# A message-passing layer on one core: two of the 25 gathers of each chunk are replaced by single-column copies out of a table held in SBUF, and by row fetches

**Profiler page.** One profiled execution on the slowest core, in us unless ns is written; L12 is line 12 of the kernel. 1 busy time (PEld: TensorE's weight loads), 2 busy tenths in 40 slices (PEclk: granted clock), 3 DMA queues, 4 the chain that ended last, 5 costly groups with the idle time before them and its releaser, 6 DMA issues.

```text
span 3925.3 us, 49055 instructions
## 1 busy us (share of the span) xinstructions
PE 2294.0 (58%) x13733; PEld 2220.8 (57%) x13733; DVE 1136.9 (29%) x3460; ACT 698.7 (18%) x1852; POOL 2949.6 (75%) x3133
## 2 busy tenths in 40 slices
PE   5856555555565555555555556555555555555555
PEld 5855555555555555555555555555555555555554
DVE  6422222222222222222322222222222222222222
ACT  5211111111111111111111111111111111111111
POOL 7777777777777777777777777777777777777775
PEclk8555555555555555555555555555555555555555
DMA  6332222232222223222222322222232222223222
GB/s 162 69 58 54 54 54 54 54 61 57 54 54 54 54 54 61 56 54 54 54 54 54 62 56 54 54 54 54 54 62 55 54 54 54 54 54 62 56 54 42
DMA packets 172671, 228.08 MB, mean 58 GB/s; under 512 B 112523, under 2 KB 112523, under 8 KB 164526
## 3 DMA queue, kind: packets, MB, share of 16 engines
q0 software_dynamic: 100000, 102.60, 14.4%
q1 hardware_dynamic: 58596, 121.06, 14.3%
q10 hardware_dynamic: 14058, 4.23, 0.9%
HBM read 218.05 MB, written 9.60 MB: 58 GB/s over the span
## 4 chain that ended last, share of the span: by engine, by line
POOL 72%; issue 24%; PE 1%; POOLq 1%; ACT 0%; DVE 0%; DMA 0%; DVEq 0%; ACTq 0%
POOL G L371 71%; POOL raw L371 1%; POOLq L393 1%; PE ps L901 0%; POOLq L394 0%; PE ps L888 0%; PE ps L855 0%; POOLq L401 0%; ACT acc L464 0%; DMA raw<-x,idx 0%; PE ps L866 0%; DVE raw L622 0%; ACT x_sb L538 0%; DMA G<-message_table,idx 0%; DMA idx<-src_t 0%
## 5 line engine op out<-in xcount | busy, mean ns | idle before, releaser
L371 POOL DMA_INDIRECT G<-message_table,idx x3075 | 2901.3, 944 | 937.2 <-issue 936.9
L901 PE MATMUL ps<-W_edge,ea 65*128 65x64 f32 x6250 | 1456.0, 420 | 1186.5 <-DMA ea<-edge_t 1185.6
L901 PEld LDWEIGHTS ps<-W_edge,ea 65*128 65x128 f32 x6250 | 1396.5, 331 | 1208.5 <-issue 1207.9
L888 PE MATMUL ps<-hot,S 128*65 128x32 f32 x6250 | 796.7, 295 | 379.7 <-DVE S L706 379.0
L888 PEld LDWEIGHTS ps<-hot,S 128*65 128x65 f32 x6250 | 751.3, 230 | 424.7 <-DVE S L706 424.5
L501 ACT ACTIVATE E<-Z,ln_alpha 128x320 f32<-128x320 f32 x625 | 350.8, 561 | 3175.0 <-DVE Z L704 3175.0
L704 DVE TENSOR_TENSOR Z<-G,ps 128x320 f32<-128x320 f32 x615 | 299.9, 488 | 1844.6 <-DMA G<-message_table,idx 1063.4
L706 DVE SCALAR_TENSOR_TENSOR S<-E,ps 128x320 f32<-128x320 f32 x625 | 304.9, 488 | 607.0 <-ACT ps L502 607.0
L502 ACT ACTIVATE ps<-Z 128x320 f32<-128x320 f32 x625 | 263.1, 421 | 0.0
L697 DVE TENSOR_TENSOR hot<-ps,dstl 128x160 f32<-128x160 f32 x625 | 201.2, 322 | 29.5 <-issue 25.5
L689 DVE TENSOR_TENSOR acc<-acc,ps 65x32 f32 x625 | 114.8, 184 | 227.5 <-issue 225.8
(11 more groups left out here) (88 smaller groups left out, 515.0 us busy)
## 6 DMA issues: line engine op xcount, KB each, us to landing
ea<-edge_t SPq DMA_DIRECT2D x125, 800.0 KB, 6.6
G<-message_table,idx POOLq DMA_INDIRECT x3075, 2.4
hx<-normed SPq DMA_DIRECT2D x125, 25.0 KB
hx<-x SPq DMA_DIRECT2D x125, 25.0 KB
out<-o_st ACTq DMA_DIRECT2D x125, 25.0 KB
idx<-src_t SPq DMA_DIRECT2D x125, 12.5 KB, 1.8
dstl<-dst_t SPq DMA_DIRECT2D x1, 1562.5 KB, 13.9
x_sb<-x SPq DMA_DIRECT2D x2, 672.0 KB
```

Source lines behind the costliest of these rows:

```text
L371: pool.indirect_dma_start(dst_rows, None, table, bass.IndirectOffsetOnAxis(idx[par][:, tile:tile + 1], 0)).then_inc(signal, 16)
L888: last = mm(agg_ps((par + q + 1) % 2), S[:, pq, t, :], hot[:, pq, t, :], start=(t == 0), stop=(t == GT - 1))
L901: last = mm(z_ps(slot)[:, t * D:(t + 1) * D], ea[par][0:D + 1, e0:e0 + TILE], W_edge[:, :], start=True, stop=True)
```

**Starting point.**

| | before |
|---|---|
| time, median of 3 runs | 3929.06 us (3926.49 to 3929.23) |
| the profiled execution: its time / its span | 3927.14 us / 3925.3 us |
| TensorE busy | 2294.0 us (58%) |
| VectorE busy | 1136.9 us (29%), 3460 instructions |
| ScalarE busy | 698.7 us (18%), 1852 instructions |
| GpSimd busy | 2949.6 us (75%), 3133 instructions |
| granted TensorE clock, mean | 0.508 |

**Reference program.**

```python
h = jnp.maximum(_layernorm(x, axis=-1), 0.0)              # x: 12500 x 64, float32
row, col = edge_index[0], edge_index[1]                   # src, dst: 400000 edges, sorted by dst
out = jnp.concatenate([h[row], edge_attr], axis=1)        # edge_attr: 400000 x 64
out = jax.nn.selu(out @ W1a + b1a) @ W1b + b1b
summed = jax.ops.segment_sum(out, col, num_segments=12500)
counts = jax.ops.segment_sum(ones, col, num_segments=12500)
mean = summed / jnp.maximum(counts, 1.0)[:, None]
g = jnp.concatenate([h, mean, u[batch]], axis=1)          # batch: all zeros
return x + jax.nn.selu(g @ W2a + b2a) @ W2b + b2b
```

**Change tried.** Tiles (2, 4) and (4, 4) of each chunk from chunk 2 on (group, tile in the group) lose their gathers. For 208 of their 256 edges the normalised feature column is taken from `pairs`, a new SBUF table: the transposed h of the prologue, node 2k in partitions 0 to 63 and node 2k + 1 in 64 to 127 of column k. One instruction copies one column of 128 values into PSUM, at an address loaded from a list into a register: 88 by VectorE (as a reduction over one element), 120 by ScalarE, in five turns among the work on the chunk ahead. VectorE then multiplies both parts by 0/1 masks, to keep one half of each column, into `cols`, and TensorE adds `cols` @ W1a[0:64] to the edge products of those two tiles (W_dup holds the weight twice). The other 48 edges are fetched by SyncE, one DMA for each table row, at an address from a register. Lists and masks of all chunks are computed in the prologue, kept in HBM and loaded chunk by chunk. The window addresses of acc are also made once; the two PSUM windows of the sums become one, and TensorE waits one group later for it. `pairs` and `acc` are placed first in SBUF, and some buffers share space.

```diff
+LEFT_TILES = ((2, 4), (4, 4))
+LEFT = len(LEFT_TILES) * TILE
+ROWS = 48
+ROWS_AT = LEFT - ROWS
+DVE_COLS = range(0, 88)
+ACT_COLS = range(88, ROWS_AT)
+DVE_TURNS = (20, 16, 16, 16, 20)
+ACT_TURNS = (24, 24, 24, 24, 24)
...
+GATHERS = [GT - sum(g == q for g, _ in LEFT_TILES) for q in range(CG)]
...
+        pairs = sb("pairs", [128, NODES // 2])
+        acc = sb("acc", [128, ACC_COLS])
...
-        def agg_ps(par):
-            return ps[0:D + 1, 2 + par, 0:WIN]
+        agg_ps = ps[0:D + 1, 2, 0:WIN]
...
+        dve_ps = ps[:, 5, BANK - len(DVE_COLS):BANK]
+        act_ps = ps[:, 3, 0:len(ACT_COLS)]
...
+        def held_at(address, start, n, size=1):
+
+            index = (address - start).with_bounds(min_val=0, max_val=4 * (n - size), guaranteed_mod_val=0, out_of_modulus=4)
+            return bass.ds(index // 4, size)
...
+            def load_lists(c, par):
+                sp.dma_start(pair[par][:, :], pair_dram[bass.ds(c, 1), :]).then_inc(list_in[par], 16)
+                for j in range(2):
+                    sp.dma_start(half[j * D:(j + 1) * D, par, 0:ROWS_AT],
+                                 half_dram[j, bass.ds(c, 1), 0:ROWS_AT].broadcast_to((D, ROWS_AT))
+                                 ).then_inc(list_in[par], 16)
...
+            def fetch_rows(par):
+                s = par * CG + LEFT_TILES[-1][0]
+                t = LEFT_TILES[-1][1]
+                for r0 in range(0, ROWS, 16):
+                    _, listed = nc.values_load_multi_w_load_instructions(
+                        row[par][0:1, r0:r0 + 16], [mybir.EngineType.SP], min_val=0, max_val=NODES - 1,
+                        skip_runtime_bounds_check_because="src holds rows of x")
+                    for r, value in enumerate(listed):
+                        e = TILE - ROWS + r0 + r
+                        sp.dma_start(G[e:e + 1, s, t * D:(t + 1) * D], P_dram[bass.ds(value, 1), :]
+                                     ).then_inc(row_in[par], 16)
...
-            def step(c, par, n, waits=True, next_idx=True):
-
-                if next_idx:
-                    if waits:
-
-                        sp.wait_ge(g_in[(1 - par) * CG + CG - 1], n * (16 * GT))
-                    load_idx(c + 1, 1 - par)
+            def step(c, par, n, lists, waits=True, next_idx=True, next_lists=True, next_rows=True):
                 sp.wait_ge(z_ok, (c - 1) * CG)
                 load_edges(c, par)
                 if waits:
                     sp.wait_ge(nd.o, c - 2)
                 load_nodes(c - 2, par, hx_in[par])
+                if next_lists:
+                    if waits:
+                        sp.wait_ge(cols_ok, c - 2)
+                        sp.sem_inc(rows_step, 1)
+                    load_lists(c + 1, 1 - par)
+                if next_idx:
+                    if waits:
+                        sp.wait_ge(g_in[(1 - par) * CG + CG - 1], n * (16 * LAST_GATHERS))
+                        sp.sem_inc(rows_step, 1)
+                    load_idx(c + 1, 1 - par)
+                sp.wait_ge(row_list_in[par], lists * 16)
+                sp.sem_inc(rows_step, 1)
+                if waits:
+                    sp.wait_ge(zg_ok, c * CG + (LEFT_TILES[-1][0] + 1 - RING))
+                    sp.sem_inc(rows_step, 1)
+                fetch_rows(par)
+                if next_rows:
+                    load_row_list(c + 2, par)
...
                     for t in range(GT):
-                        gather(G[:, s, t * D:(t + 1) * D], P_dram, par, q * GT + t, g_in[s])
+                        if (q, t) not in LEFT_TILES:
+                            gather(G[:, s, t * D:(t + 1) * D], P_dram, par, q * GT + t, g_in[s])
...
+            def fill(par, q):
+                at = sum(ACT_TURNS[:q])
+                for e0, n in runs(ACT_COLS[at:at + ACT_TURNS[q]]):
+                    _, listed = nc.values_load_multi_w_load_instructions(
+                        pair[par][0:1, e0:e0 + n], [mybir.EngineType.Activation], min_val=PAIRS_AT,
+                        max_val=PAIRS_AT + 2 * NODES - 4, skip_runtime_bounds_check_because="made from src, which holds rows of x")
+                    for e, value in zip(range(e0, e0 + n), listed):
+                        k = e - ACT_COLS[0]
+                        last = nc.scalar.copy(act_ps[:, k:k + 1], pairs[:, held_at(value, PAIRS_AT, NODES // 2)])
+                if q == CG - 1:
+                    last.then_inc(act_filled, 1)
...
                 nc.scalar.activation(E[:, slot, :], Z[:, slot, :], ACT.Exp, bias=ln_alpha[:, :])
                 nc.scalar.activation(relu_ps(slot), Z[:, slot, :], ACT.Relu).then_inc(er_ok, 1)
+                if fills:
+                    fill(1 - par, q)
...
+            def fill(par, q):
+                at = sum(DVE_TURNS[:q])
+                for e0, n in runs(DVE_COLS[at:at + DVE_TURNS[q]]):
+                    _, listed = nc.values_load_multi_w_load_instructions(
+                        pair[par][0:1, e0:e0 + n], [mybir.EngineType.DVE], min_val=PAIRS_AT,
+                        max_val=PAIRS_AT + 2 * NODES - 4, skip_runtime_bounds_check_because="made from src, which holds rows of x")
+                    for e, value in zip(range(e0, e0 + n), listed):
+                        k = e - DVE_COLS[0]
+                        last = nc.vector.tensor_reduce(out=dve_ps[:, k:k + 1], in_=pairs[:, held_at(value, PAIRS_AT, NODES // 2)],
+                                                       op=ALU.add, axis=AX.X)
+                if q == CG - 1:
+                    last.then_inc(dve_filled, 1)
+
+            def choose_halves(c, par):
+
+                dve.wait_ge(dve_filled, c - 1)
+                at = slice(DVE_COLS[0], DVE_COLS[-1] + 1)
+                nc.vector.tensor_tensor(cols[:, par, at], dve_ps, half[:, par, at], ALU.mult)
+                dve.wait_ge(act_filled, c - 1)
+                at = slice(ACT_COLS[0], ACT_COLS[-1] + 1)
+                nc.vector.tensor_tensor(cols[:, par, at], act_ps, half[:, par, at], ALU.mult).then_inc(cols_ok, 1)
+
+            def add_window(g, at):
+
                 dve.wait_ge(agg_ok, g + 1)
-                window = acc[0:D + 1, bass.ds(base, WIN)]
-                nc.vector.tensor_tensor(window, window, agg_ps(par), ALU.add).then_inc(acc_ok, 1)
...
+                window = acc[0:D + 1, held_at(at, ACC_AT, ACC_COLS, WIN)]
+                nc.vector.tensor_tensor(window, window, agg_ps, ALU.add).then_inc(acc_ok, 1)
...
                 nc.vector.tensor_tensor(Z[:, slot, :], rows, z_ps(slot), ALU.add).then_inc(zg_ok, 1)
+                if q == 0 and not (isinstance(c, int) and c < RAW):
+                    choose_halves(c, par)
+                    if fills:
+                        dve.wait_ge(cols_ok, c - 1)
+                        dve.sem_inc(cols_step, 1)
+                if fills:
+                    fill(1 - par, q)
                 dve.wait_ge(er_ok, c * CG + (q + 1))
...
-                if not (first and q < 3):
-                    pe.wait_ge(acc_ok, c * CG + (q - 2))
+                if not (first and q < 2):
+                    pe.wait_ge(acc_ok, c * CG + (q - 1))
...
                     last = mm(z_ps(slot)[:, t * D:(t + 1) * D], ea[par][0:D + 1, e0:e0 + TILE], W_edge[:, :],
-                              start=True, stop=True)
+                              start=True, stop=not (offloaded and (q, t) in LEFT_TILES))
+                    if offloaded and (q, t) in LEFT_TILES:
+                        if (q, t) == LEFT_TILES[0]:
+                            pe.wait_ge(cols_ok, c - 1)
+                            pe.sem_inc(cols_step, 1)
+                        k0 = LEFT_TILES.index((q, t)) * TILE
+                        last = mm(z_ps(slot)[:, t * D:(t + 1) * D], cols[:, par, k0:k0 + TILE], W_dup[:, :],
+                                  start=False, stop=True)
```

More of the change, by code:

```diff
@@ L65, with build @@
 NODE_Y = 128
+LEFT_TILES = ((2, 4), (4, 4))
[6 more added lines that the diff above has]
+ACT_TURNS = (24, 24, 24, 24, 24)
+assert sum(DVE_TURNS) == len(DVE_COLS) and sum(ACT_TURNS) == len(ACT_COLS)
+ROUND = 8388608.0
+PAIRS_AT = 16512
+ACC_AT = 41536
 M = NODES // CHUNKS
+GATHERS = [GT - sum(g == q for g, _ in LEFT_TILES) for q in range(CG)]
+LAST_GATHERS = GATHERS[CG - 1]
 assert M * CHUNKS == NODES and M <= 128
-def build(nc, x, src_t, dst_t, dst_first, edge_t, u0, W1a, b1a, W1bT, b1b, W2a, b2a, W2b, b2b, out):
+def build(nc, x, src_t, src_left, dst_t, dst_first, edge_t, u0, W1a, b1a, W1bT, b1b, W2a, b2a, W2b, b2b, out):
     P_dram = nc.dram_tensor("message_table", (NODES, D), F32, kind="Internal").ap()
+    pair_dram = nc.dram_tensor("pair_of", (CHUNKS, LEFT), I32, kind="Internal").ap()
+    half_dram = nc.dram_tensor("half_of", (2, CHUNKS, LEFT), F32, kind="Internal").ap()
     h_dram = nc.dram_tensor("normed", (NODES, D), F32, kind="Internal").ap()
@@ L98, in build @@
         hot = sb("hot", [128, CG, GT, WIN])
-        iota_i = sb("iota_i", [128, WIDE], I32)
-        iota = sb("iota", [128, WIDE])
```

(179 more changed lines are left out.)

31 lines of the change are left out of this document (17 added, 14 removed).

**Estimate beforehand.** GpSimd's gathers were taken to set the pace: 3929 us less 307 for 246 gathers gives 3622, and about 20 us added for turn waits and prologue lists gives 3645 us, range 3615 to 3870.

**Effect.** Change in run time: +21.2%.

The changed kernel takes 4762.84 us (median of 4 runs, 4761.39 to 4765.66) against 3929.01 us before: a ratio of 1.2123, with a 95% interval of 1.2108 to 1.2138. It is 834 us slower. By SyncE's loads of edge attributes, one per chunk, a chunk in the middle of the kernel takes 37.6 us instead of 31.2. Most of the rest lies at the end: from the last gather's start to the end of the kernel it is now 74 us, where it was 22.

A forecast was written before the change was run, and what follows sets the result against it.

The forecast's parts named there:

- The floor: GpSimd's gathers: 246 fewer at 1.25 us take 307 us off 3929, leaving 3622 us, 28.7 us a chunk.
- The one-column operations: Column copies per chunk: VectorE's 88 at 0.16 us, 14 us; ScalarE's 120 at 0.12 to 0.16 us, 14 to 19 us.
- ScalarE's sum: ScalarE per chunk: 5.2 us of today's work, 120 copies at 14 to 19 us, some 3 us of list loads; 23 to 28.
- some 3 us of list loads: ScalarE, each chunk: loading the lists of addresses for its 120 copies was to add some 3 us.
- All three fit: VectorE (26 us), ScalarE (23 to 28) and SyncE (about 25) each stay within GpSimd's 28.7 us per chunk, two narrowly.
- The stated way to the other side: If a register-addressed column costs ScalarE 0.20 us or a row fetch SyncE 0.60 us, chunks take 32 to 33 us, kernel about 4080.

**Why the prediction was wrong.**

The main cause of the measured outcome: the lists from which ScalarE and VectorE load 208 addresses per chunk into registers begin 8 bytes past a multiple of 16 in SBUF, and a value loaded from there costs 0.215 to 0.226 us instead of 0.062 to 0.069. Moving the lists by 104 bytes (and with them the 0/1 masks beside them, nothing else) took the kernel from 4762.8 to 3836.9 us. With the second of the two list buffers moved 8 bytes further still, the loads from that buffer were dear again and those from the first stayed cheap, in one trace. Taking the loads out altogether, with the copies kept, gave 3837.9.

The forecast was 3645 us, faster than the 3929 us before; the kernel takes 4762.84 us. Step by step:

- **The floor was right.** The forecast took 246 gathers of 1.25 us off the time before, as GpSimd set the pace, and got 3622 us. With the lists moved and SyncE's row fetches left out the kernel took 3624.7 us and GpSimd was the largest part of its chain.
- **The one-column operations were priced too high.** The forecast had 0.12 to 0.16 us each on ScalarE, 14 to 19 us per chunk; they come every 0.095 us (24 in 2.29 us), 11.4 us per chunk. (By its own terms ScalarE's sum came to 23 to 27 us, not 28.) On VectorE it had 0.16 us, and 16 come in 1.07 us. Each of them lasts 0.152 us and the next starts before it ends.
- **The step that failed is "some 3 us of list loads" per chunk.** The forecast put it into ScalarE's sum, and 3 us for loads, masks and waits together into VectorE's. On ScalarE five loads of 24 values take 5 x 5.15 = 25.8 us per chunk. About 1 us of each runs beside the exp and relu, and 19.8 us stand idle ahead of the copies. With 11.4 us of copies and 4.9 us of exp and relu (350.2 + 262.7 us over 125 chunks) that is 36.1 of the 37.6 us of a chunk. VectorE is over 28.7 us too: it is busy 13.4 us per chunk and idle 17.4 us ahead of its copies. The rows behind the forecast held no load of several registers, so the 3 us were a guess in a sum of measured terms, 0.025 us for each of ScalarE's 120 values. The kernel before had loads of one value (the median of 625 in its trace is 0.305 us). That would have warned: at such a price 120 values are 37 us, an estimate.
- Even with lists well placed the loads are 5 x 1.50 = 7.5 us per chunk on ScalarE and not 3, but there they cost no time.
- The Trainium skill, in "Runtime: NRT & Kernel Launch", section "Instruction fetch mechanics", says that a register load takes about 200 ns for each register even in bulk; it speaks of loads from HBM. The badly placed lists in SBUF agree with it (0.215 and 0.226 us). The well placed ones do not (0.062 and 0.069 us), nor do SyncE's row numbers (0.077 us), so there the measurement decides.
- **"All three fit" was wrong of SyncE too, hidden behind the first limit.** The forecast had 25 us per chunk, 21 of them for the 48 row fetches; with the lists moved SyncE takes 30.2 us, above GpSimd's 28.7, and is 69% of the chain. The row fetches with their three register loads take 24.0 us. The loads are 3.6 us of that, which the forecast had at nothing, and the fetches themselves 20.4. The rest is 6.2 us and not 4: it holds the lists and masks for each chunk, and a gap of 2.9 us once every two chunks, after the branch where the loop turns. So here too the largest missing term is the filling of registers. With the row fetches and their loads left out the kernel went from 3836.9 to 3624.7 us: this second limit is worth 212 us. While the lists were badly placed, leaving the row fetches out changed the time by 5 us, no more than single runs differ.
- **The stated way to the other side was the right kind with the wrong place.** It asked what follows if a column at a register's address costs 0.20 us, and got 4080 us. The column costs 0.095 us; filling the register costs 0.215 us besides, and the kernel is 680 us slower than that.
- GpSimd's 946 us of waiting for index lists is no cause of its own. It stays at 943 us when SyncE's row fetches are gone and falls to 140 us with the lists moved (97 us of waiting for VectorE beside it: together the 212 us of the second limit, and a little more). With both it is 6 us.

So 4763 us divide into three parts, if the lists are moved first: 3625 us set by the gathers, 212 us more by SyncE's row fetches, and 926 us more by where the lists begin. The change as an idea makes the kernel faster, by 2.4% with the lists moved (3836.9 us, beside 3932.0 of the kernel before on the same chip). One offset turned that into a loss of 21%. With the lists moved the time would have been inside the forecast's range, but 192 us above its middle: it had the direction right and SyncE wrong.

The traces also show what kind of price it is. Sorted by their place in the chunk, VectorE's loads from well placed lists last 0.60 us for 8 values (the window list), 1.10 for 16 and 1.35 for 20: one step of 0.25 us for every four values, on top of 0.11. From badly placed lists they last 0.96 us for 4 values and 1.84 for 8 (with loads of at most 8), 3.61 for 16 and 4.49 for 20: 0.22 us for every single value, on top of 0.08. And the 625 loads of one value in the kernel before start 4 bytes after one another, so they meet every place within 16 bytes, and all but the first last 0.30 to 0.32 us. So a single value costs the same wherever it lies. The bad place adds nothing to it; it takes away that four values come at about the price of one. That four values are read together when they share 16 bytes would fit all these numbers, but no run isolates it.

What stays open is which starts are dear for loads of several values. Loads that begin at multiples of 16 bytes were cheap: VectorE's later turns start 80, 144, 208 and 272 bytes into a list, each 16 past a multiple of 32, and the median load of 16 values took 1.10 us. Loads that begin 8 past a multiple of 16 were dear. The offsets are worked out from the kernel's constants and the order of its buffers. Loads of several values that start 4 or 12 bytes past were not run.

**What to carry to other kernels.**

When a plan moves work to operations at addresses from registers, price the filling of the registers as a term of its own, per value and per engine, from a row; in the page it shows only as "issue" ahead of the operation, and the load's own line tells it. Let every load of several values into registers begin at a multiple of 16 bytes, and look at the median load: 0.06 to 0.08 us per value is the good price here, 0.22 the bad one. Add up the engine that issues the DMAs in the same way, behind the first limit as well: 48 DMAs of one row cost SyncE 20.4 us and the loads of their 48 row numbers 3.6 us more.

**What the runs showed of the hardware that was not expected.**

- A register load from a badly placed list in SBUF costs per value, in proportion: 8 values 1.76 us, 24 values 5.15 us (ScalarE). From a well placed list it costs per four values: 16 take 1.10 us and 20 take 1.35 us (VectorE). That is a factor of 3.3 to 3.4; 8 bytes suffice, and both prices stand side by side in one trace (0.7 to 0.9 us ahead of the copies in one chunk, 3.5 to 4.4 us in the one before). A load of one value shows no such difference (0.30 to 0.32 us at every start).
- A register load runs beside operations issued before it: with loads of 8 values lasting 1.76 us, ScalarE stood idle 1.18 us ahead of its copies.
- A one-column copy at a register's address comes every 0.095 us on ScalarE, and a one-element reduction every 0.067 us on VectorE (16 in 1.07 us).
- GpSimd's gathers keep their 0.945 us beside 208 small operations per chunk on the other engines.
